# A transformer block on one core: softmax probabilities scaled by GpSimd before their transposes, in place of the value product scaled after them

**Profiler page.** One profiled execution on the slowest core, in us unless ns is written; L12 is line 12 of the kernel. 1 busy time (PEld: TensorE's weight loads), 2 busy tenths in 40 slices (PEclk: granted clock), 3 DMA queues, 4 the chain that ended last, 5 costly groups with the idle time before them and its releaser, 6 DMA issues.

```text
span 929.1 us, 22034 instructions
## 1 busy us (share of the span) xinstructions
PE 863.2 (93%) x6460; PEld 750.8 (81%) x6460; DVE 733.1 (79%) x2105; ACT 594.6 (64%) x1602; POOL 333.1 (36%) x309
## 2 busy tenths in 40 slices
PE   4679999999999999999999999999999999999978
PEld 4558888888888878888887888888888888888857
DVE  3577978888797888879788887888888797887854
ACT  1385767668576765857677585767748576675832
POOL 1422617144161613426152342615225161432312
PEclk9899999999999999999999999999999999999979
DMA  6636345271734518163361816337081542707100
GB/s 198 150 84 145 78 118 127 58 171 40 174 80 104 139 45 181 40 161 93 92 151 35 191 40 148 94 89 165 21 197 47 135 108 76 175 16 175 54 12 23
DMA packets 77873, 98.24 MB, mean 106 GB/s; under 512 B 17936, under 2 KB 44816, under 8 KB 77840
## 3 DMA queue, kind: packets, MB, share of 16 engines
q1 hardware_dynamic: 77840, 97.83, 42.8%
HBM read 22.29 MB, written 8.39 MB: 33 GB/s over the span
## 4 chain that ended last, share of the span: by engine, by line
PE 85%; DVE 8%; issue 3%; SPq 2%; DMA 1%; ACT 1%; DVEq 0%; POOL 0%; POOLq 0%; ACTq 0%
PE dense L504 19%; PE dense L360 19%; PE dense L435 17%; PE pt_bank L392 10%; PE pv_bank L408 7%; PE score_bank L376 7%; DVE inv_wide L764 4%; SPq L286 2%; DVE probs L743 2%; PE dense L419 2%; PE dense L447 2%; PE dense L457 1%; DVE probs_t L753 1%; DMA probs<-in_wq 1%; PE pv_bank L347 0%
## 5 line engine op out<-in xcount | busy, mean ns | idle before, releaser
L586 ACT ACTIVATE probs<-probs,neg_max 128x256 f32<-128x256 f32 x512 | 254.2, 500 | 5.3 <-DVE neg_max L743 5.1
L743 DVE CUSTOM_DVE_ANT_0 probs<-score_bank,mask_add 128x256 f32<-128x256 f32 x512 | 192.7, 418 | 49.1 <-PE pt_bank L392 43.8
L435 PE MATMUL dense<-w_hi,hid_hi 128*128 128x256 f32 x512 | 162.5, 317 | 0.0
L392 PE MATMUL pt_bank<-ident,probs 128*128 128x128 f32 x1024 | 155.2, 274 | 1.1 <-DVE probs_t L753 1.1
L435 PE MATMUL dense<-w_hi,hid_lo 128*128 128x256 f32 x512 | 144.5, 282 | 0.0
L435 PE MATMUL dense<-w_lo,hid_hi 128*128 128x256 f32 x512 | 144.4, 282 | 0.0
L647 ACT ACTIVATE hidden<-dense,b_col 128x512 f32<-128x512 f32 x128 | 88.3, 690 | 86.3 <-PE dense L504 55.7
L990 POOL TENSOR_TENSOR hid_lo<-hidden,hid_hi 128x512 fp32r<-128x512 f32 x64 | 82.5, 1289 | 166.0 <-DVE hid_hi L827 166.0
L376 PE MATMUL score_bank<-stack 128*128 128x256 f32 x512 | 107.3, 297 | 22.8 <-DVE neg_max L743 14.3
L392 PEld LDWEIGHTS pt_bank<-ident,probs 128*128 128x128 f32 x1024 | 118.0, 141 | 10.5 <-issue 5.3
L376 PEld LDWEIGHTS score_bank<-stack 128*128 128x128 f32 x512 | 80.9, 191 | 44.5 <-DVE neg_max L743 21.6
(11 more groups left out here) (98 smaller groups left out, 1920.5 us busy)
## 6 DMA issues: line engine op xcount, KB each, us to landing
stack<-proj SPq DMA_DIRECT2D x512, 128.0 KB, 2.4
norm<-in_x SPq DMA_DIRECT2D x16, 512.0 KB, 3.7
x_mid<-in_x SPq DMA_DIRECT2D x16, 512.0 KB, 3.7
out<-result SPq DMA_DIRECT2D x32, 256.0 KB, 2.2
probs_t<-in_w SPq DMA_DIRECT2D x2, 1024.0 KB, 9.7
adj_u<-in_adj SPq DMA_DIRECT2D x16, 128.0 KB, 3.5
probs<-in_wq SPq DMA_DIRECT2D x1, 256.0 KB, 6.0
probs<-in_wk SPq DMA_DIRECT2D x1, 256.0 KB, 6.2
```

Of the source, the lines that this page charges most:

```text
L392: last = pe.transpose(pt_bank[t % 2][:, S * k + P * q:S * k + P * q + P], probs[:, t % 4, q, P * k:P * k + P], ident[:])
L435: last = pe.matmul(bank_of(unit)[:, H * u:H * u + H], hid[a][:, piece, P * tile:P * tile + P], split["w2"][b][:, piece, :], start=(piece = ...
L586: nc.scalar.activation(probs[:, t % 4, q, :], probs[:, t % 4, q, :], ACT.Exp, bias=neg_max[:, t, q:q + 1], scale=-1.0, accum_out=row_sum[: ...
L743: nc.vector.tensor_tensor_reduce(probs[:, t % 4, q, :], score_bank[t % 2][:, S * q:S * q + S], mask_add[:, QT * b + q, :], -SCALE, HUGE, A ...
```

**Timings so far.**

| what | value |
|---|---|
| time, median of 3 runs (lowest to highest) | 929.67 us (928.73 to 929.78) |
| span of the profiled execution | 929.1 us, mean granted TensorE clock 0.989 |
| TensorE matmuls busy | 863.2 us, 93% of the span |
| DVE busy | 733.1 us, 79% |
| ScalarE busy | 594.6 us, 64% |
| GpSimd busy | 333.1 us, 36% |
| chain that ended last | PE 85%, DVE 8%, issue 3% |
| spread of the inverses, L764 on DVE, x64 | 54.8 us busy, 856 ns each |
| copy of the turned inverses, L602 on ScalarE, x64 | 23.6 us busy, 369 ns each |
| reciprocals, L760 on DVE, 128x8, x64 | 12.7 us busy, 198 ns each |
| GpSimd multiply-add with constants, L932, 128x2, x32 | 6.1 us busy, 192 ns each |

**Task.**

```python
nx = _layernorm(x, ln1_g, ln1_b)
q = (nx @ Wq + bq).reshape(B, S, HEADS, HEAD_DIM)
k = (nx @ Wk + bk).reshape(B, S, HEADS, HEAD_DIM)
v = (nx @ Wv + bv).reshape(B, S, HEADS, HEAD_DIM)
scores = jnp.einsum('bqhd,bkhd->bhqk', q, k) / np.sqrt(HEAD_DIM)
scores = jnp.where(adj_mask[:, None, :, :], scores, NEG)
attn = jax.nn.softmax(scores, axis=-1)
out = jnp.einsum('bhqk,bkhd->bqhd', attn, v).reshape(B, S, H)
x = x + out @ Wo + bo
nx = _layernorm(x, ln2_g, ln2_b)
return x + jax.nn.gelu(nx @ W1 + b1, approximate=False) @ W2 + b2
```

**Modification.** The exponentials of a head are divided by their row sums before they are turned. For each step DVE takes the reciprocals of the two row sums (128x2), and GpSimd multiplies the two 128x256 tiles of `probs` in place by them; TensorE's turn waits for that. The spread, the turning and the copy of the inverses are gone, as is the multiplication of the value product: ScalarE and DVE split the value product into its high and low part straight from its bank, all four quads on DVE, where GpSimd did two. GpSimd's other work of the first part of a pass (seeding of the result, the layer norm, the bias) is laid between the scalings. The exponentials' semaphore is now called `exps_ready`, and `probs_ready` counts scaled steps. The diff, without renamed semaphores, a tile of the biases and the call sites on TensorE and ScalarE that only drop a removed function:

```diff
@@ -38,7 +38,7 @@
 
 
 DENSE_BANK = {
-    "W2_0": 1, "W2_1": 2, "RT0": 0, "LN1T0": 1, "RT1": 0, "LN1T1": 1, "RT2": 0, "QK0": 1, "QK1": 2, "RT3": 0,
+    "W2_0": 1, "W2_1": 2, "LN1T0": 0, "LN1T1": 1, "QK0": 0, "QK1": 2,
     "Wo0": 1, "QK2": 0, "Wo1": 2, "V0": 1, "V1": 2, "LN2T0": 1, "LN2T1": 2, "QK3": 0,
     "W1_0": 1, "W1_1": 2, "W1_2": 0, "W1_3": 1, "W1_4": 2, "W1_5": 0, "W1_6": 2, "W1_7": 0,
 }
...
@@ -165,12 +165,10 @@
         mask_add = sb("mask_add", [P, TILES, S])
         neg_max = sb("neg_max", [P, STEPS, QT])
         row_sum = sb("row_sum", [P, STEPS, QT])
-        row_inv = sb("row_inv", [P, 4, QT])
-        inv_wide = sb("inv_wide", [P, QT, 4, HD])
+        row_inv = sb("row_inv", [P, STEPS, QT])
         probs = sb("probs", [P, 4, QT, S])
         probs_t = sb("probs_t", [P, 8, 512])
-        inv_t = sb("inv_t", [P, 2, S])
-        attn = sb("attn", [P, 2, S])
+        bv_wide = sb("bv_wide", [P, KC, P])
         attn_hi = sb("attn_hi", [P, KC, TOK], F32R)
         attn_lo = sb("attn_lo", [P, KC, TOK], F32R)
 
...
@@ -380,7 +377,7 @@
 
             def turn(j, t):
                 a = j - 1
-                wait(pe, probs_ready, 2 * (STEPS * a + t + 1))
+                wait(pe, probs_ready, STEPS * a + t + 1)
 
                 before, turns = (t - 2, a) if t >= 2 else (t - 2 + STEPS, a - 1)
                 if before in COPIED_BY_ACT:
...
@@ -401,7 +398,7 @@
                 last_step = 4 * quad + 3
                 wait(pe, pt_by_act, a * copied(STEPS - 1, True) + copied(last_step, True))
                 wait(pe, pt_by_dve, a * copied(STEPS - 1, False) + copied(last_step, False))
-                wait(pe, attn_ready, QUADS * a + quad)
+                wait(pe, attn_lo_ready, QUADS * a + quad)
                 for k in range(QT):
                     for g in range(4):
                         h = 4 * c + g
@@ -411,15 +408,6 @@
                                          start=(k == 0), stop=(k == QT - 1))
                 last.then_inc(pv_done, 1)
 
-            def turn_inverse(j, quad):
-                unit = f"RT{quad}"
-                wait(pe, wide_ready, QUADS * (j - 1) + quad + 1)
-                wait_free(pe, j, unit)
-                for q in range(QT):
-                    last = pe.transpose(bank_of(unit)[:, P * q:P * q + P],
-                                        inv_wide[:, q].rearrange("p g d -> p (g d)"), ident[:])
-                last.then_inc(filled[plan.bank(unit)], 1)
-
...
@@ -480,9 +468,7 @@
 
             def project_out(j, b):
                 unit = f"Wo{b}"
-                done = QUADS * (j - 1) + KC * (b + 1)
-                wait(pe, attn_hi_ready, done)
-                wait(pe, (attn_lo_by_pool, attn_lo_by_dve)[b], KC * j)
+                wait(pe, attn_lo_ready, QUADS * (j - 1) + KC * (b + 1))
                 wait_free(pe, j, unit)
                 for t in range(QT):
                     tile = QT * b + t
...
@@ -527,7 +513,6 @@
                     if now and t in (10, 13):
                         turn_norm1(j, (t - 10) // 3)
                     if before and t % 4 == 3 and t > 3:
-                        turn_inverse(j, (t - 7) // 4)
                         values(j, (t - 7) // 4)
                 if before:
                     turn(j, 14)
...
@@ -585,7 +569,7 @@
                     wait(act, max_ready, 2 * (STEPS * a + t) + q + 1)
                     nc.scalar.activation(probs[:, t % 4, q, :], probs[:, t % 4, q, :], ACT.Exp,
                                          bias=neg_max[:, t, q:q + 1], scale=-1.0,
-                                         accum_out=row_sum[:, t, q:q + 1]).then_inc(probs_ready, 1)
+                                         accum_out=row_sum[:, t, q:q + 1]).then_inc(exps_ready, 1)
 
             def copy_turned(j, t):
                 if t not in COPIED_BY_ACT:
@@ -595,18 +579,13 @@
                 wait(act, pv_done, QUADS * a + t // 4 - 1)
                 nc.scalar.copy(probs_t[:, t % 8, :], pt_bank[t % 2][:]).then_inc(pt_by_act, 1)
 
-            def copy_inverse(j, quad):
-                unit = f"RT{quad}"
-                wait_filled(act, j, unit)
-                wait(act, attn_ready, QUADS * (j - 1) + quad - 1)
-                nc.scalar.copy(inv_t[:, quad % 2, :], bank_of(unit)[:, 0:S]).then_inc(read[plan.bank(unit)], 1)
-
             def split_attn(j, quad):
                 b, c = quad // KC, quad % KC
                 if quad == 0 and plan.has(j, 2):
                     wait_filled(act, j, "W1_7", back=1)
-                wait(act, attn_ready, QUADS * (j - 1) + quad + 1)
-                nc.scalar.copy(attn_hi[:, c, S * b:S * b + S], attn[:, quad % 2, :]).then_inc(attn_hi_ready, 1)
+                wait(act, pv_done, QUADS * (j - 1) + quad + 1)
+                nc.scalar.copy(attn_hi[:, c, S * b:S * b + S],
+                               pv_bank[:, S * (quad % 2):S * (quad % 2) + S]).then_inc(attn_hi_ready, 1)
 
             def split_norm1(j, k):
                 wait_filled(act, j, f"LN1T{k}")
@@ -658,10 +637,8 @@
                         exps(j, t)
                         if t >= 2:
                             copy_turned(j, t - 2)
-                        if t in (9, 13):
-                            split_attn(j, (t - 9) // 4)
-                        if t % 4 == 3 and t > 3:
-                            copy_inverse(j, (t - 7) // 4)
+                        if t in (8, 12):
+                            split_attn(j, (t - 8) // 4)
                     if now and t in (11, 14):
                         split_norm1(j, (t - 11) // 3)
                 if before:
...
@@ -752,35 +728,16 @@
                 wait(dve, pv_done, QUADS * a + t // 4 - 1)
                 nc.vector.tensor_copy(probs_t[:, t % 8, :], pt_bank[t % 2][:]).then_inc(pt_by_dve, 1)
 
-            def invert(j, quad):
-
-                a = j - 1
-                wait(dve, wide_ready, QUADS * a + quad)
-                wait(dve, probs_ready, 2 * (STEPS * a + 4 * quad + 4))
-                nc.vector.reciprocal(row_inv[:], row_sum[:, 4 * quad:4 * quad + 4, :]).then_inc(inv_ready, 1)
-                if quad > 0:
-                    wait_filled(dve, j, f"RT{quad - 1}")
-                wait(dve, inv_ready, QUADS * a + quad + 1)
-                nc.vector.tensor_copy(inv_wide[:], row_inv[:].rearrange("p g q -> p q g").unsqueeze(3)
-                                      .broadcast_to([P, QT, 4, HD])).then_inc(wide_ready, 1)
-
-            def normalise(j, quad):
-                wait(dve, pv_done, QUADS * (j - 1) + quad + 1)
-                wait_read(dve, j, f"RT{quad}")
-
-                wait(dve, attn_hi_ready, QUADS * (j - 1) + quad - 1)
-                if quad in (2, 3):
-                    wait(dve, attn_lo_by_pool, KC * (j - 1) + quad - 1)
-                nc.vector.tensor_tensor(attn[:, quad % 2, :], pv_bank[:, S * (quad % 2):S * (quad % 2) + S],
-                                        inv_t[:, quad % 2, :], ALU.mult).then_inc(attn_ready, 1)
+            def invert(j, t):
+                wait(dve, exps_ready, 2 * (STEPS * (j - 1) + t + 1))
+                nc.vector.reciprocal(row_inv[:, t, :], row_sum[:, t, :]).then_inc(inv_ready, 1)
 
             def split_attn(j, quad):
                 b, c = quad // KC, quad % KC
-                wait(dve, attn_ready, QUADS * (j - 1) + quad + 1)
                 wait(dve, attn_hi_ready, QUADS * (j - 1) + quad + 1)
-                nc.vector.tensor_tensor(attn_lo[:, c, S * b:S * b + S], attn[:, quad % 2, :],
+                nc.vector.tensor_tensor(attn_lo[:, c, S * b:S * b + S], pv_bank[:, S * (quad % 2):S * (quad % 2) + S],
                                         attn_hi[:, c, S * b:S * b + S].bitcast(F32),
-                                        ALU.subtract).then_inc(attn_lo_by_dve, 1)
+                                        ALU.subtract).then_inc(attn_lo_ready, 1)
 
             def split_norm1(j, k):
                 unit = f"LN1T{k}"
@@ -836,23 +793,21 @@
                     if before:
                         if 2 <= t < STEPS - 2:
                             maxima(j - 1, t + 2)
+                        if t >= 1:
+                            invert(j, t - 1)
                         if t >= 2:
                             copy_turned(j, t - 2)
-                        if t % 4 == 1 and t > 1:
-                            invert(j, (t - 5) // 4)
-                        if t % 4 == 0 and t > 4:
-                            normalise(j, (t - 8) // 4)
+                        if t in (8, 12):
+                            split_attn(j, (t - 8) // 4)
                     if now and t in (11, 14):
                         split_norm1(j, (t - 11) // 3)
                     if two_before and t == 7:
                         add_mlp(j, 0)
                 if before:
-                    invert(j, 3)
+                    invert(j, 15)
                     copy_turned(j, 14)
                 if two_before:
                     add_mlp(j, 1)
-                if before:
-                    normalise(j, 2)
```

(83 more changed lines are left out.)

**Predicted.** TensorE set the pace before; the change closes a once-a-step loop through DVE, GpSimd and TensorE. Likeliest 12 x (2.75 - 1.68) less 1 us, in 16 passes: +190, or +505 by the dearer multiplication; predicted 1120 us, range 1040 to 1480.

**After the run.** Change in run time: +35.6%.

The changed kernel takes 1260.95 us (median of 4 runs, 1258.45 to 1263.37) where the kernel before takes 929.22 us: 1.3564 times as long, 95% interval 1.3542 to 1.3586, so 332 us more. Its profiled execution has a span of 1261.3 us, at a mean granted TensorE clock of 0.908 against 0.989.

A forecast was written before the change was run, and what follows sets the result against it.

The forecast's parts named there:

- TensorE's savings: Two transposes a quad, 25.3 us in all, with 18.7 us of waiting ahead, removed; claimed lost inside the loop except about 1 us.
- The case that it named as the strongest on the other side: Scaling keeps ahead of the turns despite the loop; 18.7 us of waits and part of the transposes return: about 900 us.
- the 1 us that was subtracted for the last quad: In each pass, the only part of TensorE's saving from the removed inverse turning expected to show, about 1 us.
- the second price of the multiplication: GpSimd's per-partition-scalar form, 1223 ns: loop 4.4 us, +505 us, so 1435 us; held nearly as likely as the first price.

**Why the prediction was right on the direction and the mechanism, and 141 us short.**

**The cause of the 332 us.** The changed order makes DVE take the reciprocals of step t-1 behind the maxima of step t+2; those maxima wait for the turn of step t-2; GpSimd scales behind the reciprocals; and the next turn waits for the scaling. Turn, maxima, reciprocals, scaling, turn: a loop through three engines that goes round once a step, 2.9 to 3.0 us instead of 1.8. With the reciprocals moved ahead of the maxima and nothing else changed the kernel took 1049.3 us instead of 1261.0, and with them a whole step earlier 993.5: the order alone is worth 267 of the 332 us. Nor was it GpSimd's load: with its layer norm and bias addition cut to two columns a tile the changed kernel still took 1256.5 us. The prediction had this loop and its members right before any run, and the direction with it. What it did not see is the second part of the cost, the late first turn of each pass.

**What the turned inverses gave back.** The prediction held that TensorE's savings vanish while the loop sets the pace. With the scaling left out the kernel took 910.2 us, 20 us under the kernel before, so the savings are there and small; in the changed kernel they are nowhere to be seen. The case that it named as the strongest on the other side, about 900 us if the scaling kept ahead of the turns, is near that 910, but no kernel with all of its scaling and other work came close: the best order took 993.5 us.

**The price of a multiplication.** The rows of before held two prices for GpSimd on 256 columns, about 0.40 us from a multiply-add with constants and 1.22 from a subtract and multiply with per-partition scalars, and the prediction leaned on the first while giving the second nearly as much weight. Measured: 0.479, and 0.93 for two behind one another. The layer norm on the same engine and shape still took 1.218 in the changed kernel, so a per-partition scalar alone does not make the slow form. The Trainium skill's page "GPSIMD Engine Reference", section "Elementwise — side-by-side cycle accounting", has short operation bodies at 1.03 cycles an element, bound by the port; with 0.19 us of fixed time from the two-column form that makes an estimate of 0.41 us at 1.2 GHz, below the measured 0.479, and the measurement decides.

**The step of the sum that was too small.** It stood at +190 us: in each of 16 passes 12 steps, each longer by a round of 2.75 us less a step of before of 1.68, and 1 us off for the turned inverses of the last quad. Measured, in us a pass:

- The loop itself: turn 0 to turn 12 grew from 21.8 to 35.7, +13.9 against +12.8. The round was 2.98 on average rather than 2.75. In one round of 2.95 us the two multiplications took 0.93 against 0.80, the hand-overs 0.51 against 0.39 (0.21 from the reciprocals to GpSimd, 0.17 from the turn to DVE, 0.13 from GpSimd to the turn, where every other round has 0.06) and the turn 0.66 against 0.60, while maxima and reciprocals took 0.85 against 0.96. The step of before between turn 0 and 12 was 1.82. The 1.68 was an average with the quick last steps, and it was divided by 16 turns where there are 15 steps between them: from turn 0 to turn 15 it was 26.6 / 15 = 1.77. 18 us in all, of which some 7 are the shorter stretch at half the clock at the first turn.
- The first turn, +3.2, which the sum left out: 51 us, the largest miss. The chain from exponentials to turn is paid there once a pass: turn 0 came 5.17 us behind the `result` addition in each of the three orders of the reciprocals that were tried, and 2.17 without scaling.
- The granted clock, about +2: some 32 us. Behind steps in which the engine had waited over and over, a stretch of almost 7 us at 0.50 of full clock (1.2 GHz) came in every pass; the sum kept the full clock.
- The end of the pass: +0.9 for the value product that waits for DVE's direct split, +0.4 in the last three steps, and the 1 us that was subtracted for the last quad did not show. About 36 us.

These add up to 137 of the 141 us. The range of 1040 to 1480 us held, since it was wide enough for the second price of the multiplication; it was not that price that moved the time.

Why the first turn is late, from the timeline of the changed kernel (ScalarE, GpSimd and DVE in three blocks, then the turn):

```profile
574.58 0.49 ACT L570 ACTIVATE probs<-probs,neg_max 128x256 f32<-128x256 f32 x1
574.98 0.19 ACT L570 ACTIVATION_READ_ACCUMULATOR probs<-probs,neg_max 128x1 f32 x1
```

```profile
573.13 2.57 POOL L907 TENSOR_TENSOR result<-x_mid,b_all 128x1024 f32<-128x1024 f32 x1
577.23 0.94 POOL L895 TENSOR_SCALAR probs<-probs,row_inv 128x256 f32<-128x256 f32 x2 [1.52 <-DVE row_inv L733]
```

```profile
570.77 0.69 DVE L787 TENSOR_TENSOR hid_lo<-hidden,hid_hi 128x512 fp32r<-128x512 f32 x1
...
573.49 2.76 DVE L787 TENSOR_TENSOR hid_lo<-hidden,hid_hi 128x512 fp32r<-128x512 f32 x1
...
576.86 0.15 DVE L733 RECIPROCAL row_inv<-row_sum 128x2 f32<-128x2 f32 x1
```

```profile
578.29 1.11 PE L389 MATMUL pt_bank<-ident,probs 128*128 128x128 f32 x4 [2.83 <-POOL probs L895]
```

The exponentials of step 0 were done at 575.17, but DVE was held in a subtraction that took 2.76 us instead of 0.69, and then did two maxima, so that the reciprocals came at 576.86 and the turn at 578.29. The long subtraction lies across GpSimd's addition (573.13 to 575.70) and ends 0.55 us behind it. By that the trace agrees with the Trainium skill's page "SBUF — State Buffer", section "SBUF: two separate sides", where the port pair that DVE and GpSimd share is an exclusive lock and the loser blocks for the whole instruction. The kernel before had the same pair of instructions (2.77 us for the subtraction), but there no turn waited for what DVE did next. Had the reciprocals followed the exponentials at once, they would have come up to 1.7 us sooner (576.86 - 575.17); but GpSimd was in its own addition until 575.70, so the scaling and the turn would have come at most 1.5 us sooner (577.23 - 575.70), an estimate from these rows.

**What was wrong on the way.** The first reading was that opening the loop, by moving DVE's reciprocals ahead of its maxima, would leave only the wait at the first turn. It left a second loop, round once in two steps, 3.56 us a pair. Moving the reciprocals a whole step earlier brought turn 5 to turn 12 from 14.9 to 12.5 us. Cutting GpSimd's layer norm and bias addition to two columns a tile gave 4 us with the one-step loop, 14 with the two-step loop and 19 with the reciprocals a whole step earlier. These gains are partly hidden by the clock: with the two-step loop and in most passes of the last case a stretch at half the clock at the first turns cost about 1 us a pass. In the best order with all work done, 993.5 us, 83 us remain over the kernel without scaling: 48 of them are the first turn (3.0 us a pass), 40 are turn 0 to turn 12 (22.1 us a pass against 19.6); these are read from single passes and add up to 88. Cutting GpSimd's other work took turn 0 to turn 12 to 20.5 (19.5 in the passes whose steps ran at the full clock), with 0.4 lost again in the last three steps, and was worth those 19 us. What fraction of the first turn's wait the shared port makes was not tried by itself; by the estimate above, DVE's lateness makes at most half of it.

**What to carry to other kernels.**

When an operation is moved to another engine, write down for each instruction what it waits for and what stands ahead of it in its own engine's program, and follow the chain until it closes; the number of steps that the chain spans divides its length, and here the order whose loop spans one step, 2.9 us round, cost 332 us, while the same work with the reciprocals a step earlier, a chain that spans three steps, cost 64. A small instruction that a later engine waits for (here a reciprocal of 0.16 us) belongs ahead of a large one that waits for that engine. And an idle engine is no room by itself: GpSimd was at 36%, but any loop or any wait at the start of a pass is paid in full before that room is used.

**What the runs showed of the hardware.**

GpSimd's TENSOR_SCALAR on 128x256 float32 has at least two speeds: 479 ns for multiply, multiply with one per-partition scalar and one constant, 1218 ns for subtract, multiply with two per-partition scalars. Which of the operation and the second scalar makes the difference was not tried. And a TensorE that is still busy for 76% of the span, but waits 1 to 2 us in every step, was granted half its clock in a stretch of almost 7 us of each pass (0.50 from 613 to 619 us, for one, behind 30 us with 18.38 busy at 1.00), where in the kernel before the same part of the pass showed 1.00. What such a stretch costs depends on who sets the pace: with GpSimd's other work cut and the reciprocals early, turn 0 to turn 12 took 20.5 us with one and 19.5 without, and with GpSimd's queue full in the first steps (the reciprocals early, no work cut) 22.1 us either way. A DVE subtraction of 0.69 us took 2.76 when it began during a GpSimd addition of 2.57 us.
